# Attention stage: the q and k chain placed later in every round, its transfers issued by two engines

**Profile.** One profiled execution on the slowest core, in us unless ns is written; L12 is line 12 of the kernel. 1 busy time (PEld: TensorE's weight loads), 2 busy tenths in 40 slices (PEclk: granted clock), 3 DMA queues, 4 the chain that ended last, 5 costly groups with the idle time before them and its releaser, 6 DMA issues.

```text
span 731.2 us, 16686 instructions
## 1 busy us (share of the span) xinstructions
PE 588.9 (81%) x6220; PEld 392.9 (54%) x6220; DVE 524.8 (72%) x1414; ACT 388.9 (53%) x691; POOL 275.9 (38%) x384
## 2 busy tenths in 40 slices
PE   1889974456589999999998567988777999999675
PEld 1677762454245455455444466877554555665454
DVE  7998858666657767766623768998898776676695
ACT  4598857321377877786787732221574222221474
POOL 7255565211335245244210322777445121111243
PEclk9999995565699999999999578999899999999999
DMA  8401123002113023113110000000000000000012
GB/s 324 98 2 32 32 89 116 0 1 65 34 35 67 27 42 67 32 37 67 34 35 2 1 1 0 1 0 0 2 0 1 0 1 0 1 0 1 1 43 73
DMA packets 35990, 24.98 MB, mean 34 GB/s; under 512 B 22298, under 2 KB 33116, under 8 KB 35532
## 3 DMA queue, kind: packets, MB, share of 16 engines
q1 hardware_dynamic: 31236, 19.24, 9.8%
q0 software_dynamic: 4032, 4.16, 2.9%
q10 hardware_dynamic: 648, 0.59, 0.3%
HBM read 10.32 MB, written 2.10 MB: 17 GB/s over the span
## 4 chain that ended last, share of the span: by engine, by line
PE 35%; issue 18%; DVE 17%; ACT 13%; POOL 7%; DVEq 5%; POOLq 4%; DMA 1%; ACTq 0%
ACT z L388 4%; PE ps L874 4%; POOL shared L440 4%; PE ps L1116 4%; PE ps L1111 3%; ACT shared L1182 3%; DVEq L351 2%; DVE shared L1796 2%; POOLq L372 2%; PE ps L1102 2%; PE ps L1103 2%; PE ps L853 2%; PE ps L924 2%; DVE st L350 2%; PE ps L687 2%
## 5 line engine op out<-in xcount | busy, mean ns | idle before, releaser
L1258 ACT ACTIVATE shared<-ps 128x1024 f32<-128x1024 f32 x144 | 144.6, 1024 | 50.7 <-PE ps L853 49.9
L369 POOL TENSOR_TENSOR rstd<-arg,minus_half 128x4 f32<-128x4 f32 (+1 forms) x56 | 64.0, 1143 | 229.9 <-DVE arg L357 149.3
L388 ACT ACTIVATE z<-x_tile,shift,rstd 128x128 f32<-128x128 f32 (+1 forms) x192 | 78.4, 483 | 47.8 <-POOL shift L373 43.4
L874 PE MATMUL ps<-shared 128*32 128x512 f32 (+7 forms) x1024 | 79.2, 417 | 6.8 <-DVE shared L1614 6.6
L440 POOL DMA_DIRECT2D shared<-shared x84 | 48.5, 585 | 52.8 <-PE ps L853 46.8
L853 PE MATMUL ps<-shared 36*64 36x448 bf16 (+7 forms) x1024 | 57.4, 289 | 0.0
L526 POOL TENSOR_TENSOR shared<-shared 128x512 f32<-128x512 f32 x32 | 35.5, 1109 | 42.4 <-ACT shared L1173 42.3
L407 PE MATMUL ps<-ident,z 128*128 128x128 f32 x128 | 27.6, 355 | 26.5 <-ACT z L388 25.3
L350 DVE BATCH_NORM_STATS2 st<-x_tile 128x6 f32<-128x128 f32 (+1 forms) x224 | 48.3, 277 | 0.0
L874 PEld LDWEIGHTS ps<-shared 128*32 128x32 f32 x1024 | 25.5, 109 | 41.7 <-issue 32.2
L1182 ACT ACTIVATE shared<-shared 128x128 f32<-128x128 f32 x128 | 44.3, 495 | 0.0
(11 more groups left out here) (194 smaller groups left out, 1405.6 us busy)
## 6 DMA issues: line engine op xcount, KB each, us to landing
shared<-shared SPq DMA_DIRECT2D x96, 48.0 KB
shared<-shared POOLq DMA_DIRECT2D x84, 48.0 KB, 3.4
shared<-in_x_blocks SPq DMA_DIRECT2D x4, 512.0 KB, 6.7
x_tile<-in_x SPq DMA_DIRECT2D x1, 2048.0 KB, 11.1
shared<-shared SPq DMA_DIRECT2D x16, 128.0 KB, 2.6
shared<-in_zeros SPq DMA_DIRECT2D x2, 1024.0 KB, 6.2
out_x<-x_tile SPq DMA_DIRECT2D x8, 256.0 KB, 2.3
late<-in_dft_f SPq DMA_DIRECT2D x1, 768.0 KB, 4.2
```

Of the source, the lines that this page charges most:

```text
L369: ins = e.tensor_tensor(rstd[q][:, 0:k, :], arg[q][:, 0:k, :], minus_half[:, 0:k * NT].rearrange("p (k i) -> p k i", k=k), ALU.pow)
L388: ins = e.activation(z[q][:, i, :], x_tile[:, tile(seq(stage, b), i)], ACT.Identity, bias=shift[q][:, i:i + 1], scale=rstd[q][:, 0, i:i + 1])
L874: ins = e.matmul(bank(4)[32 * i:32 * i + 32, KB * j:T], v_pair[q][:, j, 4 * g + i, :], pr_, start=(j == 0), stop=(j == 4))
L1258: e.activation(dst, src, ACT.Exp, scale=SCALE).then_inc(s("p_ready"), 1)
```

**Timings so far.**

| | before |
|---|---|
| median of runs | 732.31 us |
| the profiled execution's own time | 733.06 us |
| its span | 731.2 us |
| TensorE busy | 588.9 us (81%) |
| VectorE busy | 524.8 us (72%) |
| ScalarE busy | 388.9 us (53%) |
| GpSimd busy | 275.9 us (38%) |
| 144 exponentials of attention | 144.6 us, 1024 ns each |
| first and last of them start at | 188.1 and 397.4 us |

**Reference program.**

```python
q1 = (x_bigram @ W1_q).reshape(B, T, H, 4); q2 = (x_bigram @ W2_q).reshape(B, T, H, 4)
k1 = (x @ W1_k).reshape(B, T, H, 4);        k2 = (x @ W2_k).reshape(B, T, H, 4)
L_q = exterior(q1, q2)      # six products p1[i]*p2[j] - p1[j]*p2[i], divided by their length
JL_k = exterior(k1, k2) @ _J6.T
attn = softmax(where(causal, einsum('bqhc,bkhc->bhqk', L_q, JL_k) * 6 ** -0.5, -inf))
v = x @ W_v + b_v
x = x + einsum('bhqk,bkhd->bqhd', attn, v).reshape(B, T, D) @ W_o + b_o
```

**Patch.** The order of the chain on every engine is moved, and nothing else is computed. `lines_b`, `guess_len`, `lengths` and `unit_rows` of sequence b + 1 move from round b - 1 into round b: the guess comes behind the third exponential, and the two turns behind the sixth and seventh score unit instead of the first and second. The turn and the projection of sequence b + 2 move from behind units 3 to 8 to behind units 8 to 13. On the way into attention ScalarE no longer carries transfers of q nor the guess for sequence 1 ahead of its first exponential; GpSimd takes one half of both sides, and `unit_rows(0)` moves into the stage before. There q and k go by two semaphores, one for each issuing queue, and not one for each side.

```diff
@@ -421,15 +421,11 @@
...
-        def q_loads(b):
-
-            return 16 * QK_LOADS // 2 * (b + 2)
-
-        def k_loads(b):
-
-            return 16 * QK_LOADS // 2 * b
-
-        def load_qk(e, b, side, halves=(0, 1)):
+        def loads(b):
+
+            return 16 * QK_LOADS // 2 * (b + 1)
+
+        def load_qk(e, b, side, signal, halves=(0, 1)):
...
@@ -438,7 +434,7 @@
...
                             e.dma_start(qkT[b % 2][first:first + COMPS, :, T * side:T * side + T],
-                                        parts[HALF_ROWS * half:HALF_ROWS * (half + 1), side, x, :]).then_inc(s("k_loaded" if side == 1 and b > 0 else "q_loaded"), 16)
+                                        parts[HALF_ROWS * half:HALF_ROWS * (half + 1), side, x, :]).then_inc(s(signal), 16)
...
@@ -489,9 +485,7 @@
...
                     e.wait_ge(s("scored"), UNITS * (b - 1))
-                load_qk(e, b, 0, (0, 1) if b > 0 else (0,))
-                if b == 0:
-                    load_qk(e, b, 1, (0,))
+                load_qk(e, b, 0, "loaded", (0, 1) if b > 0 else (0,))
             od = out.rearrange("(n p) c -> p n c", p=P)
...
@@ -586,23 +580,24 @@
...
                     lengths(0, 0)
+                    load_qk(e, 0, 0, "loaded_by_pool", (1,))
+                    load_qk(e, 0, 1, "loaded_by_pool", (1,))
                     ln_rstd(e, stage, 2, 0)
...
                     add_bias(1, 1)
-                    lengths(1, 1)
                     def body(b, q):
+                        if inside(b + 1):
+                            lengths(b + 1, 1 - q)
+                        if inside(b + 3):
+                            ln_rstd(e, stage, b + 3, 1 - q)
+                        if inside(b + 2):
+                            add_bias(b + 2, q)
                         if inside(b + 1):
...
                                 e.wait_ge(s("scored"), UNITS * b)
-                            load_qk(e, b + 1, 1)
-                        if inside(b + 2):
-                            add_bias(b + 2, q)
-                        if inside(b + 3):
-                            ln_rstd(e, stage, b + 3, 1 - q)
-                        if inside(b + 2):
-                            lengths(b + 2, q)
+                            load_qk(e, b + 1, 1, "loaded_by_pool")
                     pairs(e, body, fixed=True)
...
@@ -822,9 +817,8 @@
...
                 if u == 0:
-                    e.wait_ge(s("q_loaded"), q_loads(b))
-                    if b > 0:
-                        e.wait_ge(s("k_loaded"), k_loads(b))
+                    e.wait_ge(s("loaded"), loads(b))
+                    e.wait_ge(s("loaded_by_pool"), loads(b))
                 if not (isinstance(b, int) and b == 0 and u < 2):
...
@@ -935,14 +929,14 @@
...
                 elif stage == "attn":
-                    e.wait_ge(s("attn_init"), 1)
-                    e.wait_ge(s("b_v_wide"), 1)
-
-                    e.matmul(bank(4)[:, 0:C], b_v_wide[:, :], w_o[:, :], start=True, stop=False)
-                    e.matmul(bank(4)[:, 0:C], ones_row[:, :], b_o_row[:, :], start=False, stop=True).then_inc(s("bias_bank"), 1)
                     turn_side(0, 0)
...
                     turn_z7(1, 1)
+                    e.wait_ge(s("attn_init"), 1)
+                    e.wait_ge(s("b_v_wide"), 1)
+
+                    e.matmul(bank(4)[:, 0:C], b_v_wide[:, :], w_o[:, :], start=True, stop=False)
+                    e.matmul(bank(4)[:, 0:C], ones_row[:, :], b_o_row[:, :], start=False, stop=True).then_inc(s("bias_bank"), 1)
                     project(1, 1, 0, (0, 1))
...
@@ -950,61 +944,56 @@
...
                     def body(b, q):
...
+
+                        for u in range(UNITS):
+                            scores(b, q, u)
+                            if b > 0:
+                                if u == 0:
+                                    weigh(b - 1, 1 - q, 4, 0)
+                                if u == 1:
+                                    weigh(b - 1, 1 - q, 4, 1)
+                                if u == 2:
+                                    weigh(b - 1, 1 - q, 5)
+                                if u == 4:
+                                    turn_pv(b - 1, 1)
+                            if inside(b + 1):
+                                if u == 5:
+                                    turn_side(b + 1, 0)
+                                if u == 6:
+                                    turn_side(b + 1, 1)
+                            if u == 6:
+                                weigh(b, q, 0, 0)
+                            if u == 7:
+                                weigh(b, q, 0, 1)
+                            if inside(b + 2):
+                                if u == 8:
+                                    turn_z7(b + 2, q)
+                                if u == 10:
+                                    project(b + 2, q, 0, (0,))
+                                if u == 11:
+                                    project(b + 2, q, 0, (1,))
+                                if u == 12:
+                                    project(b + 2, q, 1, (2,))
+                                if u == 13:
+                                    project(b + 2, q, 1, (3,))
+                            if u == 8 and b > 0:
+                                turn_att(b - 1)
+                            if u == 9:
+                                weigh(b, q, 1, 0)
+                            if u == 10:
+                                weigh(b, q, 1, 1)
+                            if u == 11 and b > 0:
+                                out_rows(b - 1)
+                            if u == 12:
+                                weigh(b, q, 2)
+                            if u == 13 and inside(b + 1):
+                                value_rows(b + 1, 1 - q)
+                            if u == 14:
+                                weigh(b, q, 3, 0)
+                            if u == 15:
+                                weigh(b, q, 3, 1)
+                            if u == 16:
+                                turn_pv(b, 0)
                     pairs(e, body, fixed=True)
...
@@ -1273,19 +1262,18 @@
...
                     guess_len(0, 0)
-                    load_qk(e, 0, 0, (1,))
                     copy_z(1, 1)
-                    load_qk(e, 0, 1, (1,))
-                    ln_norm(e, stage, 2, 0)
-                    guess_len(1, 1)
+                    load_qk(e, 0, 1, "loaded", (0,))
                     stage_gate(e, stage)
...
                             expo_u(b, q, u)
-                            if u == 14 and inside(b + 2):
-                                guess_len(b + 2, q)
-                            if u == 3 and inside(b + 2):
+                            if b == 0 and u == 0:
+                                ln_norm(e, stage, 2, 0)
+                            if u == 2 and inside(b + 1):
+                                guess_len(b + 1, 1 - q)
+                            if u == 9 and inside(b + 2):
                                 copy_z(b + 2, q)
...
@@ -1592,10 +1580,9 @@
...
                 e.wait_ge(s(("q_turned", "k_turned")[side]), b + 1)
-                if b > 0 and side == 0:
-                    e.wait_ge(s("q_loaded"), q_loads(b - 1))
-                if b > 1 and side == 1:
-                    e.wait_ge(s("k_loaded"), k_loads(b - 1))
+                if b > 0:
+                    e.wait_ge(s("loaded"), loads(b - 1))
+                    e.wait_ge(s("loaded_by_pool"), loads(b - 1))
                 src = bank((7, 5)[side])[0:2 * HALF_ROWS, :]
...
@@ -1695,6 +1682,8 @@
...
                                 lines_b(0)
+                            if b == 6:
+                                unit_rows(0)
                         continue
...
@@ -1706,46 +1695,43 @@
...
                     stage_gate(e, stage)
+                    split(0, 0)
+                    split(0, 1)
                     e.wait_ge(s("bias_bank"), 1)
                     e.tensor_copy(att_bias[:, :], bank(4)[:, 0:C]).then_inc(s("att_bias"), 1)
-                    unit_rows(0)
-                    split(0, 0)
-                    split(0, 1)
                     ln_stats(e, stage, 2, 0)
...
                     lines_a(1)
-                    lines_b(1)
                     e.wait_ge(s("attn_init"), 1)
                     copy_v(0, 0)
-                    unit_rows(1)
                     def body(b, q):
+                        if inside(b + 1):
+                            lines_b(b + 1)
+                        if inside(b + 3):
+                            ln_stats(e, stage, b + 3, 1 - q)
                         if b > 0:
                             norm_att(b - 1, 0)
+                            copy_pv(b - 1, 1)
+                        if inside(b + 1):
+                            unit_rows(b + 1)
+                        if b > 0:
+                            norm_att(b - 1, 1)
                         if inside(b + 1):
                             split(b + 1, 0)
```

(26 more changed lines are left out.)

**Forecast.** TensorE was taken to bound the steady rounds, whose gains and new wait cancel to 0 us; some 6 to 7 us off round 0 gave 732.3 - 6.8 = 725.5 us, with a range of 718 to 733.

**Outcome.** Slower: a run takes 2.6% more time than it did.

The changed kernel took 749.26 us (median of four runs, 747.65 to 751.07) against 731.8 us before. The ratio of the mean times is 1.0255, with a 95% interval of 1.0203 to 1.0306: slower, where 725.5 us was forecast.

What follows compares the result with a forecast made beforehand.

Steps and rivals of the forecast that it cites:

- TensorE bounds the rounds: Steady attention rounds: TensorE busy 25.41 of 27 us at full clock, so at most about 1.6 us a round can be won.
- The gain on the way in: Entry into attention, round 0: earlier projection copy and first exponential near 178 us, net some 6 to 7 us off.
- the guess would hold up the fourth exponential: Round 0: with the first exponential near 178 us, the fourth would be held up by the guess until about 186 us.
- The wait before the turn: Steady rounds: TensorE reaches the turn after about 7.5 us, the chain ends about 9 us in, a wait of some 1.5 us.
- The saving of 0.96 us at the weighting: Steady rounds: the weighting's 0.96 us wait for VectorE's copy can be won, as long products no longer stand ahead of it.
- The two cancel: I put the steady rounds at 0 us: Steady rounds: savings of 0.96 and 0.35 us against some 1.5 us of new wait; 0 us, give or take 0.5 each.
- The strongest way to the other side: Compressed chain misses each round: seven rounds lose about 1.5 us net each, ending at 737 us; slower by over 1%: 0.12.
- Its other branch: Steady rounds: k transfers from GpSimd land after the eighteenth unit by 1 to 2 us, part of the 737 us case.

**Why the prediction was wrong.**

The main cause of the slowdown: the change puts the last links of the q and k chain, from squared lengths to unit rows, into the first units of the very round that needs them. There TensorE, which bounds the stage, stands idle for 1.66 us behind the fifth score unit and for 1.67 us before the turn of the q and k sides, and with these waits its clock falls to half for 3.4 to 6.8 us a round. A middle round of attention went from 27.1 to 31 us. From round 1 to the last exponential it is 27.9 us, 14.9 of them idle time and 13.0 the same matmuls at a slower clock. With both waits taken away (GpSimd's Newton step on the inverse lengths left out and the layer norm statistics moved behind the unit rows) a middle round took 26.7 us, and the kernel went from a ratio of 1.0255 to 0.9916 of the kernel before. The forecast had 0.991, but for a kernel that leaves nothing out.

- **That TensorE bounds the rounds** (25.41 us busy of a 27 us window at full clock before) was right. It is why every wait shows in the time.
- **The gain on the way in**, forecast at 6 to 7 us, was right: 6.6 us from the squared length of sequence 0 to the first exponential of round 1 (59.1 us before, 52.5 us after). The first exponential was forecast near 178 us and came at 179.1, partly by luck: 3.8 of its 9 us lie in front of the moved work, at a point that came anywhere from 155.9 to 160.5 us in six kernels with the new entry.
- **That the guess would hold up the fourth exponential** until about 186 us: it started at 184.0, right behind the guess, which waited for nothing and took 0.6 us.
- **The wait before the turn**, forecast at some 1.5 us, measured 1.67 us in round 4, and 0.4 to 3.9 us in the others from 1 to 6. The turn came 8.45 us into the round, where 9 was forecast. One part was missed: GpSimd's four operations took 3.07 us and not 2.05, since 1.15 us passed between the first and the second; in the kernel before this gap stood there in round 5 alone. That the forecast came close all the same is luck: the guess started 3.4 us into the round, and the forecast had it at about 5. In round 5 the wait was 3.92 us. There no statistics delay the copy, so TensorE comes to the rows sooner, as in the kernel with the copy earlier (2.88 us), and the unit rows took 2.14 us instead of 1.09 beside an addition on GpSimd.
- **The saving of 0.96 us at the weighting** was right: that wait is not there any more.
- **"The two cancel: I put the steady rounds at 0 us"** is the step that failed; measured were 3.8 to 4.0 us a middle round. Two terms were missing from it. The first is a second wait of 1.66 us: VectorE's lengths and statistics at the round's start stand ahead of its copy of the weighted values, which TensorE needs behind the fifth unit. The sum weighed the copy later in the round, not this one. The second is the clock: in the changed kernel 3.4 us of two rounds and 6.8 us of four others ran at half clock. In the run with the turns one unit later, two neighbouring rounds with the same 1.93 us idle took 29.15 us with 3.4 us at half clock and 30.59 us with 6.8, so each 3.4 us cost about 1.4. The forecast counted a wait at its own length, and spoke of the clock on the way in alone. For round 4 the pieces give 1.66 + 1.67 - 0.35 - 0.96, 0.27 for one small new wait and about 1.4 for the clock, 3.7 us, and 3.8 were measured.
- **The strongest way to the other side** named this chain and priced it at 737 us, 1.5 us net a round (its own terms, 725.5 + 7 x 1.5, give 736). Its direction was right and its size too small by the same two terms. Its condition, a wait of 3 us before the turn, was met in round 5 alone. Its other branch, transfers that land late, did not happen: in round 4 GpSimd issued its last one at about 325 us, and the next round's scores began at 334.62 without a wait for a transfer, as in every round from 1 on.

Against the rival reading that the longer serial chain sets the period by itself speaks the run in which both turns came one unit later: it was faster than the change (ratio 1.0168; 197.4 us and not 205.1 from round 1 to the last exponential). Against the late copy as the one cause speaks the run in which it alone came earlier: 1.0278, as the change. Either wait alone is enough to lose the clock: with 1.66 us left behind the fifth unit, 3.4 or 6.8 us of a round ran at 1.2 GHz; with 2.88 us left before the turn, 3.4 us did.

What stays open: why the same 1.66 us brought 6.8 us at half clock in one round and 3.4 in the next. A wait of 1.19 us brought none in a round without the Newton step, while pauses of 0.99 us and less brought 3.4 us in round 2 of the kernel with later turns and the earlier copy, and none in its rounds 3 and 4. How the entry's 6.6 us divide between the transfers on two queues, the earlier unit rows and the later guess was not tried.

**What to carry to other kernels.**

Where an engine is busy 94% of a round, a chain of other engines that feeds it needs slack of its own. Moving its last links next to their reader saves time once, at the entry, and pays for it in every round. When a chain is moved, look at what its operations now stand in front of on each engine: here the wait that was overlooked belonged to a copy outside the chain, which came to stand behind the chain's squared lengths and another sequence's statistics. And a wait of TensorE is not priced at its own length: a round with one such wait, 1.66 us long, lost up to 2.9 us more through the clock (30.6 us less 25.8 us of work and 1.93 us idle). So the edits that left a wait gained at most 1.5% here, and the pair that left neither gained over 3%.

**What the runs showed of the hardware.**

**A gap at GpSimd's first drain behind its transfers.** After a batch of 12 transfers issued by GpSimd, the first drain on that engine (an instruction that lets its earlier work finish) was followed by a gap that the profile puts down to nothing. In the changed kernel the batch ended at about 325 us and the first operation came at 339.63; behind it the next one waits:

```profile
339.63 0.39 POOL L567 TENSOR_TENSOR shared<-shared 128x128 f32<-128x128 f32 x1 [14.62 <-ACT shared L1260]
341.17 0.45 POOL L569 TENSOR_TENSOR shared<-shared 128x128 f32<-128x128 f32 x1 [1.15 <-issue]
```

Before the change the first drain of a round stood in the layer norm, off the chain and close behind the batch, and the gap was 1.66 to 3.19 us:

```profile
288.87 1.24 POOL L369 TENSOR_TENSOR rstd<-arg,minus_half 128x4 f32<-128x4 f32 x1
293.30 0.20 POOL L373 TENSOR_TENSOR shift<-minus_mean,rstd 128x4 f32<-128x4 f32 x1 [3.19 <-issue]
```

Round 5 of the kernel before had no layer norm behind the batch, and there the 1.15 us already stood inside the Newton step:

```profile
351.32 0.40 POOL L573 TENSOR_TENSOR shared<-shared 128x128 f32<-128x128 f32 x1 [8.17 <-ACT shared L1271]
352.87 0.46 POOL L575 TENSOR_TENSOR shared<-shared 128x128 f32<-128x128 f32 x1 [1.15 <-issue]
```

On the way into attention after the change it was 6.12 us. Without the Newton step, whose drains then are gone, the gap moved behind the next operation with a drain and measured 1.14 us there. That it is the drain and not something else behind the transfers is inferred from where the gap moved; no run takes the drain or the transfers away alone.

**VectorE beside GpSimd.** The three products of the unit rows take 1.09 us, also where GpSimd's power over 128x4 elements runs beside them; in round 5 they took 2.14 us while GpSimd added two operands of 128x512:

```profile
342.64 1.26 POOL L580 TENSOR_TENSOR x_tile<-x_tile,att_bias 128x512 f32<-128x512 f32 x1
```

```profile
342.71 2.14 DVE L1575 TENSOR_TENSOR shared<-shared 128x384 f32<-128x384 f32 x3 [3.17 <-POOL shared L573]
```

The Trainium skill, "GPSIMD Engine Reference", section "1. Specifications", says that GpSimd's interfaces to SBUF are shared with VectorE, with contention where a VectorE instruction has two SBUF inputs, as these have. The traces agree: in round 5 of all six kernels with the new order the products took 2.14 or 2.15 us, all of it in the first of them, and 1.08 to 1.10 us in every other round. No run moved the addition away.
